# Two transformer blocks: engine programs as explicit lists of stages, with some products and the epsilon moved to VectorE

### What is the reference?

```python
x = x + g_msa * attn(modulate(ln(x), sh_msa, sc_msa))
x = x + g_mlp * mlp(modulate(ln(x), sh_mlp, sc_mlp))     # ln: (x-mu)*rsqrt(var+1e-6)
# block 0: causal attention over the 32 tokens, 16 heads of 9; silu MLP, 144 -> 576 -> 144
# block 1: attention among the 16 heads of each single token, gelu MLP:
attn = jax.nn.softmax(jnp.einsum('nthd,ntkd->nthk', q * scale, k), axis=-1)
out  = jnp.einsum('nthk,ntkd->nthd', attn, v)
```

### Which lines change?

`turn` and `pipeline` go. Each of the four compute engines gets one explicit list of calls, a stage and a tile each, so the order differs from tile to tile. The lists interleave tiles otherwise than fixed lags did, and 56 filler matmuls stand where 54 stood. Many `freed` waits go; in their place some explicit waits stand in the lists. Of the products, VectorE takes whole pieces of 4 heads in one instruction: for scores pieces 2 and 3 of tiles 0 and 7; for values pieces 0 and 1 of tiles 0 and 7 and piece 0 of tiles 1 to 6. The epsilon is added by VectorE (`variance_eps`) for every norm, and each piece has a semaphore of its own. For the last tile three stages use other PSUM banks.

```diff
             def inverse_root(t, i):
-                pool.wait_ge(S[f"var{i}"], t + 1)
-                nc.gpsimd.tensor_tensor(ve[i][:], mv[i][:, 1:2], epst[:], ALU.add).then_inc(S[f"pool_ve{i}"], 1)
-                pool.wait_ge(S[f"pool_ve{i}"], t + 1)
+                pool.wait_ge(S[f"ve{i}"], t + 1)
                 nc.gpsimd.tensor_tensor(rstd[i][:], ve[i][:], mhalf[:], ALU.pow).then_inc(S[f"rstd{i}"], 1)
...
+            def variance_eps(t, i):
+                dve.wait_ge(S[f"var{i}"], t + 1)
+                nc.vector.tensor_scalar_add(ve[i][:], mv[i][:, 1:2], EPS).then_inc(S[f"ve{i}"], 1)
...
+            def score_products(t, piece):
+                dve.wait_ge(S["act_qkv"], t + 1)
+                head_scores(nc.vector, t, slice(piece * HG, (piece + 1) * HG)).then_inc(S[f"pq{piece}"], 1)
+
+            def value_products(t, piece):
+                dve.wait_ge(S["act_p1"], t + 1)
+                head_values(nc.vector, t, slice(piece * HG, (piece + 1) * HG)).then_inc(S[f"pa{piece}"], 1)
...
+        def third_norm_bank(t):
+            return bank_a if t == LAST else bank_f
+        def up1_banks(t):
+            return bank_b if t == LAST else bank_f, bank_s[:, LAST - t] if t >= LAST - 1 else bank_e
+        def project1_bank(t):
+            return bank_c if t == LAST else bank_f
...
-            def turn(i, have):
-                if have(4):
-                    t = i - 4
-                    score_products(t, 0)
...
-            pipeline(pool, turn)
+            score_products(6, 0)
+            score_products(6, 2)
+            score_products(6, 3)
+            score_products(6, 1)
+            value_products(6, 1)
+            inverse_root(7, 2)
+            value_products(6, 2)
+            value_products(6, 3)
+            inverse_root(5, 3)
+            score_products(7, 0)
+            score_products(7, 1)
+            value_products(7, 3)
+            value_products(7, 2)
+            inverse_root(6, 3)
+            inverse_root(7, 3)
...
```

More of the change, by code:

```diff
@@ L418, in _ @@
-            pipeline(pool, turn)
+                    last = head_values(nc.gpsimd, t, slice(h, h + HP))
+                last.then_inc(S[f"pa{piece}"], 1)
+            inverse_root(0, 0)
+            rest_of_setup()
+            inverse_root(1, 0)
+            inverse_root(2, 0)
+            inverse_root(0, 1)
+            inverse_root(3, 0)
+            inverse_root(0, 2)
+            inverse_root(1, 1)
+            inverse_root(4, 0)
+            score_products(0, 1)
+            score_products(0, 0)
@@ new lines, in _ @@
+            exp_causal(0)
+            copy_queries(1)
+            copy_probs(0)
+            copy_context(0)
+            spread_keys(1)
+            spread_values(1)
+            copy_norm(0, 1)
+            modulation(1)
+            copy_norm(2, 0)
+            tanh_hidden(0)
+            exp_causal(1)
+            copy_queries(2)
+            copy_probs(1)
+            spread_keys(2)
+            copy_context(1)
+            spread_values(2)
+            copy_norm(3, 0)
+            copy_norm(0, 2)
@@ new lines, in _ @@
+            copy_qkv(0)
+            copy_norm(1, 1)
+            spread_values(3)
+            exp_causal(2)
+            tanh_hidden(1)
+            spread_keys(3)
+            copy_probs(2)
+            copy_queries(3)
+            exp_heads(0)
+            copy_context(2)
+            copy_norm(4, 0)
+            copy_norm(1, 2)
+            copy_qkv(1)
+            copy_norm(2, 1)
+            exp_causal(3)
+            spread_keys(4)
+            tanh_hidden(2)
+            spread_values(4)
@@ new lines, in _ @@
+            copy_probs(3)
+            copy_queries(4)
+            exp_heads(1)
+            copy_context(3)
+            copy_norm(5, 0)
+            copy_queries(5)
+            copy_norm(2, 2)
+            exp_causal(4)
+            spread_keys(5)
+            copy_qkv(2)
+            copy_norm(3, 1)
+            copy_norm(0, 3)
+            tanh_hidden(3)
+            gelu_hidden(0)
+            copy_probs(4)
+            spread_values(5)
+            exp_heads(2)
+            copy_context(4)
@@ new lines, in _ @@
+            copy_norm(6, 0)
+            copy_norm(3, 2)
+            exp_causal(5)
+            copy_qkv(3)
+            copy_norm(4, 1)
+            copy_norm(1, 3)
+            copy_queries(6)
+            spread_keys(6)
+            tanh_hidden(4)
+            gelu_hidden(1)
+            copy_probs(5)
+            spread_values(6)
+            exp_heads(3)
+            copy_norm(7, 0)
+            copy_context(5)
+            copy_norm(4, 2)
+            copy_queries(7)
+            copy_qkv(4)
@@ new lines, in _ @@
+            copy_norm(5, 1)
+            tanh_hidden(5)
+            exp_causal(6)
+            spread_keys(7)
+            copy_probs(6)
+            spread_values(7)
+            copy_norm(2, 3)
+            copy_context(6)
+            exp_heads(4)
+            gelu_hidden(2)
+            copy_norm(5, 2)
+            copy_qkv(5)
+            copy_norm(6, 1)
+            exp_causal(7)
+            copy_norm(3, 3)
+            tanh_hidden(6)
+            gelu_hidden(3)
+            copy_probs(7)
@@ new lines, in _ @@
+            exp_heads(5)
+            copy_context(7)
+            copy_norm(6, 2)
+            copy_qkv(6)
+            copy_norm(7, 1)
+            tanh_hidden(7)
+            copy_norm(4, 3)
+            exp_heads(6)
+            gelu_hidden(4)
+            copy_norm(7, 2)
+            copy_qkv(7)
+            exp_heads(7)
+            copy_norm(5, 3)
+            gelu_hidden(5)
+            copy_norm(6, 3)
+            gelu_hidden(6)
+            copy_norm(7, 3)
+            gelu_hidden(7)
@@ new lines, in _ @@
+            variance(2, 0)
+            causal_sum_inverse(0)
+            variance_eps(2, 0)
+            causal_context(0)
+            gate(0, 0)
+            residual(0, 0)
+            statistics(0, 1)
+            variance(0, 1)
+            variance_eps(0, 1)
+            centre(0, 1)
+            centre(2, 0)
+            modulate(0, 1)
+            modulate(2, 0)
+            statistics(3, 0)
+            variance(3, 0)
+            halve_w2()
+            dve.wait_ge(S["var0"], 4)
+            statistics(4, 0)
@@ new lines, in _ @@
+            centre(3, 0)
+            variance_eps(3, 0)
+            causal_max(1)
+            causal_shift(1)
+            silu_hidden(0)
+            modulate(3, 0)
+            gate(0, 1)
+            dve.wait_ge(S["xm0"], 4)
+            variance(4, 0)
+            causal_sum_inverse(1)
+            residual(0, 1)
+            causal_context(1)
+            statistics(0, 2)
+            variance(0, 2)
+            variance_eps(0, 2)
+            centre(0, 2)
+            variance_eps(4, 0)
@@ new lines, in _ @@
+            modulate(0, 2)
+            statistics(5, 0)
+            gate(1, 0)
+            residual(1, 0)
+            statistics(1, 1)
+            variance(1, 1)
+            variance_eps(1, 1)
+            centre(1, 1)
+            causal_max(2)
+            modulate(1, 1)
+            causal_shift(2)
+            centre(4, 0)
+            score_products(0, 2)
+            modulate(4, 0)
+            score_products(0, 3)
+            sum_scores(0, 2)
+            sum_scores(0, 1)
+            silu_hidden(1)
@@ new lines, in _ @@
+            sum_scores(0, 3)
+            sum_scores(0, 0)
+            heads_max(0, 0)
+            variance(5, 0)
+            heads_shift(0)
+            gate(1, 1)
+            variance_eps(5, 0)
+            residual(1, 1)
+            causal_sum_inverse(2)
+            statistics(1, 2)
+            variance(1, 2)
+            causal_context(2)
+            variance_eps(1, 2)
+            centre(1, 2)
+            causal_max(3)
+            modulate(1, 2)
+            value_products(0, 0)
@@ new lines, in _ @@
+            value_products(0, 1)
+            gate(2, 0)
+            residual(2, 0)
+            heads_sum(0)
+            statistics(2, 1)
+            causal_shift(3)
+            variance(2, 1)
+            heads_sum_inverse(0)
+            variance_eps(2, 1)
+            centre(2, 1)
+            sum_values(0, 3)
+            modulate(2, 1)
+            sum_values(0, 1)
+            sum_values(0, 0)
+            sum_values(0, 2)
+            heads_context(0, 2)
+            centre(5, 0)
+            heads_to_rows(0)
@@ new lines, in _ @@
+            sum_scores(1, 1)
+            features_to_rows(0)
+            sum_scores(1, 0)
+            silu_hidden(2)
+            sum_scores(1, 3)
+            sum_scores(1, 2)
+            modulate(5, 0)
+            heads_max(1, 2)
+            gate(0, 2)
+            heads_shift(1)
+            causal_sum_inverse(3)
+            gate(2, 1)
+            causal_context(3)
+            residual(2, 1)
+            residual(0, 2)
+            statistics(2, 2)
+            statistics(0, 3)
+            variance(2, 2)
@@ new lines, in _ @@
+            statistics(6, 0)
```

(353 more changed lines are left out.)

542 lines of the change are left out of this document (220 added, 322 removed), and 2 rows, old and new, of the table S.

### What does the profiler show before the change?

One profiled execution on the slowest core, in us unless ns is written; L12 is line 12 of the kernel. 1 busy time (PEld: TensorE's weight loads), 2 busy tenths in 40 slices (PEclk: granted clock), 3 DMA queues, 4 the chain that ended last, 5 costly groups with the idle time before them and its releaser, 6 DMA issues.

```text
span 196.9 us, 5670 instructions
## 1 busy us (share of the span) xinstructions
PE 170.1 (86%) x2230; PEld 126.4 (64%) x2230; DVE 138.8 (70%) x382; ACT 85.4 (43%) x195; POOL 121.3 (62%) x215
## 2 busy tenths in 40 slices
PE   7997975988978888999999999999678889669974
PEld 2363363974863775789689688968548746347652
DVE  6432227146878998898998999889897986766411
ACT  3134154155355355655757565574525413432010
POOL 4310101113969969977995995899499499776100
PEclk9999699699999999999999999999999999966999
DMA  6941554999993000000000000000000000000000
GB/s 173 244 183 26 135 139 141 240 267 224 230 232 64 3 0 3 3 2 3 15 3 0 18 3 0 5 20 0 5 15 0 3 0 15 5 15 0 0 15 18
DMA packets 8477, 12.16 MB, mean 62 GB/s; under 512 B 1538, under 2 KB 7170, under 8 KB 8450
## 3 DMA queue, kind: packets, MB, share of 16 engines
q1 hardware_dynamic: 8196, 11.73, 24.2%
q10 hardware_dynamic: 254, 0.07, 0.1%
HBM read 10.98 MB, written 0.81 MB: 60 GB/s over the span
## 4 chain that ended last, share of the span: by engine, by line
PE 59%; POOL 18%; DVE 13%; issue 5%; ACT 4%; POOLq 0%; DVEq 0%
POOL pa L246 10%; PE bank_f L992 7%; PE bank_b L992 7%; PE bank_a L920 6%; POOL pq L238 5%; PE bank_f L1009 4%; PE bank_e L1018 3%; DVE s L673 3%; PE bank_f L1030 3%; PE bank_e L1009 3%; PE bank_e L992 2%; POOL rstd L367 2%; PE bank_a L854 2%; PE bank_f L848 2%; PE bank_s L904 2%
## 5 line engine op out<-in xcount | busy, mean ns | idle before, releaser
L246 POOL TENSOR_TENSOR pa<-P,QKV 128x288 f32<-128x288 f32 x64 | 48.9, 792 | 1.5 <-ACT P L503 1.5
L238 POOL TENSOR_TENSOR pq<-QKV 128x288 f32<-128x288 f32 x64 | 46.3, 763 | 1.0 <-ACT QKV L499 1.0
L365 POOL TENSOR_TENSOR ve<-mv,epst 128x1 f32<-128x1 f32 x32 | 6.5, 202 | 60.1 <-DVE mv L604 60.1
L697 DVE TENSOR_REDUCE bank_d<-pa 128x36 f32<-128x576 f32 x32 | 24.0, 749 | 5.0 <-POOL pa L246 5.0
L673 DVE TENSOR_REDUCE s<-pq 128x64 f32<-128x576 f32 x32 | 22.7, 741 | 2.4 <-POOL pq L238 2.3
L367 POOL TENSOR_TENSOR rstd<-ve,mhalf 128x1 f32<-128x1 f32 x32 | 17.9, 560 | 2.5
L613 DVE SCALAR_TENSOR_TENSOR bank_d<-X,mv,MOD 128x144 f32<-128x144 f32 x32 | 12.1, 394 | 7.0 <-ACT MOD L437 5.8
L992 PE MATMUL bank_f<-xmT,w1m 128*128 128x128 f32 x64 | 13.6, 297 | 1.1 <-ACT xmT L445 1.1
L992 PE MATMUL bank_b<-xmT,w1m 128*128 128x128 f32 x64 | 13.8, 300 | 0.7 <-ACT xmT L445 0.5
L1009 PE MATMUL bank_f<-w,hT 128*128 128x144 f32 (+1 forms) x80 | 11.8, 295 | 2.4 <-DVE X L635 2.4
L622 DVE SCALAR_TENSOR_TENSOR xm<-bank_d,rstd,MOD 128x144 f32<-128x144 f32 x32 | 10.2, 344 | 4.7 <-POOL rstd L367 3.8
(11 more groups left out here) (134 smaller groups left out, 388.4 us busy)
## 6 DMA issues: line engine op xcount, KB each, us to landing
MOD<-kept SPq DMA_DIRECT2D x16, 216.0 KB, 5.8
MOD<-kept SPq DMA_DIRECT2D x16, 108.0 KB, 3.6
MOD<-kept SPq DMA_DIRECT2D x24, 54.0 KB, 3.3
wa<-in_wa SPq DMA_DIRECT2D x4, 270.0 KB, 5.1
w<-in_dn SPq DMA_DIRECT2D x2, 360.0 KB, 6.5
w1m<-in_up SPq DMA_DIRECT2D x2, 288.0 KB, 5.5
out<-X SPq DMA_DIRECT2D x8, 72.0 KB, 1.6
X<-in_x SPq DMA_DIRECT2D x1, 432.0 KB, 6.3
```

Of the source, the lines that this page charges most:

```text
L238: return engine.tensor_tensor(pq[:, hs], q.unsqueeze(2).broadcast_to([P, n, H, HD]), k.unsqueeze(1).broadcast_to([P, n, H, HD]), ALU.mult)
L246: return engine.tensor_tensor(pa[:, hs], p.unsqueeze(2).broadcast_to([P, n, HD, H]), v.unsqueeze(1).broadcast_to([P, n, HD, H]), ALU.mult)
L697: nc.vector.tensor_reduce(o1[:, hs], pa[:, hs], axis=AX.X, op=ALU.add).then_inc(S["dve_o1"], 1)
```

### What were the times without the change?

| | us |
|---|---|
| measured, median of 3 (range) | 196.97 (196.58 to 199.09) |
| the profiled execution's own time / its span | 198.72 / 196.9 |
| TensorE matmuls busy | 170.1 (86%) |
| VectorE busy | 138.8 (70%) |
| GpSimd busy | 121.3 (62%) |
| ScalarE busy | 85.4 (43%) |

### Did it help?

New time over old: 0.9475, so faster.

The changed kernel takes 187.01 us (median of 4 runs, 185.81 to 188.08) against 196.83 us before: the ratio is 0.9475, with a 95% interval of 0.9373 to 0.9577. The two profiled executions lie further apart (198.72 us before, 185.81 us after) than the medians do, since each kernel's executions spread over 2 to 3 us; about 3 us of the 12.9 us between their spans are that spread.

A forecast was written before the change was run, and what follows sets the result against it. TensorE was taken to bound the middle, attention over heads with GpSimd's products both ends. Gains at tiles 0, 5, 6 and 7, plus epsilon and earlier stages, summed to 13 us, less 1 us for stalls: 185 us, range 177 to 192 us.

The forecast's parts named there:

- Stages that may start earlier give about 1 us with the epsilon: Whole kernel: epsilon moved to VectorE and stages that may start earlier together give about 1 us.
- TensorE's clock: From 170 to 180 us: TensorE busy only 6.12 us, its clock falling to 0.71; no term in the sum.
- In the middle nothing is gained; VectorE goes to 16.9 us a tile, just under TensorE's 17.2 us: Filled middle: TensorE repeats the chain every 17.2 us; VectorE rises from about 15.9 to 16.9 us; no gain.
- A stall of VectorE of 2 us a tile ends at 197 us: Six tiles: VectorE becomes the limit, giving back 12 us; chances 0.10 within 2%, 0.06 slower by over 2%.
- A product costs VectorE 0.75 us, and GpSimd loses 22 us of products: 14 moved pieces: 0.75 us each on VectorE, taken from its reduction; GpSimd loses about 22 us.
- Halving tile 7's scores gives 2.7 us, its values as much: Last tile: sharing halves the 5.79 us of scores, about 2.7 us after hand-overs; values give about as much.
- Tile 0's scores and values give 2 us each: Start of the kernel: sharing tile 0's score and value products gives 2 us each.
- GpSimd's 6.5 us: Epsilon work of the norms: GpSimd loses 6.5 us, VectorE gains 2 to 3 us.

### Why the time was right and the reasons mostly were not

The forecast was 185 us, within 177 to 192 us; measured were 187.01 us. The direction and the size held. The sum behind them did not: it gave 12.4 us to the sharing of products between GpSimd and VectorE (less 1 us for stalls) and 1 us to the order and the epsilon. That the total came out near is in part luck: the sharing brought far less than its terms and the order far more.

**The main cause.** The gain of 9.8 us has two halves that depend on each other. The new order of the stages alone, with every product on GpSimd, gives 4.8 us (191.93 against 196.68 us). Sharing the products gives the other 4.9 us, but only on top of the new order: in the old order the same 14 pieces on VectorE cost 5.8 us (202.45 us). I had argued from GpSimd's time on the chain and had taken the lists for a detail.

**"Stages that may start earlier give about 1 us with the epsilon": mis-sized.** Tile 0's first residual starts at 22.86 instead of 30.88 us, 8.0 us earlier, before any product over heads. In the old program block 1's modulation product and six filler matmuls (4.2 us) stood ahead of tile 1's transpose, and tile 1's first stages ahead of tile 0's next step; the product and the fillers did nothing for tile 0. Moving only the first stages of TensorE and ScalarE in the old kernel, with three fillers fewer, brought every later tile 4.2 us forward in the trace and 1.9 us in the medians. Such rows were in the chain of the profile before, and I had not read them.

**TensorE's clock: seen, and given no term.** The prediction named the clock of 0.71 from 170 to 180 us and left it out of its sum. In the same execution of the kernel before the granted clock was also at or near the lower of its two levels (1.2 of 2.4 GHz) twice ahead of tile 0's QKV copy: 0.50 from 20.75 to 23.4 us, in which the six fillers stand, and 0.56 from 34 to 37.9 us. From 10 to 20 us TensorE had been busy for 8.43 us there, and for 9.62 us in the changed kernel, whose clock was 1.00 up to 120 us. Pieces of the chain that ended last show the price; first the kernel before, each row 16 matmuls of one tile's hidden layer:

```profile
34.17 3.66 PE bank_b L992 x16
...
134.34 1.98 PE bank_b L992 x16
...
176.46 3.75 PE bank_f L992 x16
...
189.02 2.02 PE bank_f L992 x16
```

and the changed kernel, where the four QKV matmuls of one tile met its own low stretch (1.65 us for tile 0's):

```profile
27.86 2.02 PE bank_b L1376 x16
...
38.44 1.65 PE bank_e L1398 x4
...
134.87 3.21 PE bank_e L1398 x4
```

By these rows the low clock lengthened the chain by about 3.4 us before, and by another 1.2 us at the fillers (six took 2.67 us there, five took 1.19 us at the end), and by 1.6 us in the changed kernel. So some 3 us of the 12.9 us between the two profiled spans may be the clock, part of them in the 8.0 us above. This is an estimate; no run isolates the clock. It is not only these two executions: the mean clock was 0.956 to 0.974 in every one of the kernel before that was timed beside the experiments, and 0.973 to 0.987 in the changed kernel's four.

**"In the middle nothing is gained; VectorE goes to 16.9 us a tile, just under TensorE's 17.2 us": wrong in the old order, and too low in the new one.** I compared busy times, but a program in a fixed order needs every link of its chain. With only value piece 0 of tiles 1 to 6 on VectorE and the old turns kept, a turn took 18.1 us and the kernel 201.79 us, though VectorE was busy for just 18.2 of 20 us. The 1.01 us of the product lay between a norm's statistics and the variance that GpSimd waits for, and behind it stood GpSimd's value products and the next norm's power: the turn grew by nearly the whole product, so the links over VectorE and GpSimd had next to no slack beside TensorE's 17.2 us. In the new lists other stages stand around the product, and the six pieces pay: with them back on GpSimd the kernel takes 192.21 us, 5.2 us more. 1.5 us of that stand between tile 2's and tile 7's QKV copies (83.2 against 84.7 us).

**"A stall of VectorE of 2 us a tile ends at 197 us": the right danger.** It is what happens when the sharing comes without the new order; the time then was 202.45 us, above the 197 to 201 us I gave it.

**"A product costs VectorE 0.75 us, and GpSimd loses 22 us of products": the first true only beside an idle GpSimd, the second mis-sized.** In the changed kernel the ten value products took 1.01 us each on average, and GpSimd's rose from 0.79 to 0.88 us and its score products from 0.76 to 0.82 us, so that its products fell by 13.9 us (95.2 to 81.3) and not by 22.

**"Halving tile 7's scores gives 2.7 us, its values as much": mis-sized.** From tile 7's QKV copy to its exponents the changed kernel takes 7.3 us, the one before 9.0 us. The new order with nothing shared takes 8.3 us, so the sharing has 1.0 us of these 1.7 us. VectorE, which must also sum all four pieces and do other tiles' residuals, became the link that ended last: in the changed kernel its two score products and four sums, with two short steps of other tiles between them, fill 155.2 to 160.5 us. With the ends shared but the middle not, that stretch is 8.3 us too, as with nothing shared: VectorE had waited for GpSimd's last values of tile 6 and began its first score product 1.9 us after the copy had ended (0.3 us in the changed kernel). From the exponents to the end of the span it is 23.8 us before, 22.4 us in the changed kernel and 23.2 us with the new order alone: 0.8 us for the values. With the middle shared and the ends not the kernel takes 191.69 us, so the ends are worth 4.7 us in the medians.

**"Tile 0's scores and values give 2 us each": not found.** From tile 0's QKV copy to tile 2's both kernels take 31.0 us. In the new order it is 32.2 us with nothing shared and 31.6 us with the ends shared.

**The epsilon.** GpSimd's 6.5 us went and VectorE got 4.5 us, not the 2 to 3 us forecast. With the epsilon back on GpSimd the ratio to the kernel before is 0.9466, against 0.9475; no effect can be told from this.

**What stays open.** In the new order neither the ends nor the middle alone moves the time, and both together move it by 4.9 us. The traces show one half of the reason: with the middle pieces on GpSimd its values of tile 6 are late, VectorE starts tile 7's products late, and sharing these brings nothing up to the exponents. The other half, why the middle alone brings nothing, is not shown: its 2 us between tile 2's and tile 7's copies are there (82.4 against 85.0 us with nothing shared), and before and behind them its profiled execution took 2.7 us longer than the one with nothing shared, part of it at a low clock. Whether another place in the old turns would have made the sharing pay wasn't tried beyond two places, both slower by 5 to 6 us.

### What carries over to other kernels?

When two engines are both near full, moving work from the third to one of them is not judged by busy sums: find the place in the instruction order where the moved piece will stand, and ask which link waits behind it. Look first at what stands ahead of the first tile's steps in each engine's program (fillers, constants for later stages): time won there is kept by every tile. Read the granted clock along the chain too, before an early lead is put down to the order alone. And test a change of order and a change of placement apart; here one was worth 5 us, the other minus 6 us, and the two together 10 us.

### What did the hardware show that was not expected?

VectorE and GpSimd slow each other when both multiply two SBUF operands. In the run with only the sharing, VectorE's two score products of tile 7 began at 173.34 us, as GpSimd's four ended (173.58 us). The timelines of the two engines:

```profile
173.34 1.52 DVE L238 TENSOR_TENSOR pq<-QKV 128x576 f32<-128x576 f32 x2
...
170.67 2.91 POOL L238 TENSOR_TENSOR pq<-QKV 128x288 f32<-128x288 f32 x4 [0.34 <-ACT QKV L510]
```

In the changed kernel the same instructions overlap:

```profile
155.20 1.12 DVE L243 TENSOR_TENSOR pq<-QKV 128x576 f32<-128x576 f32 x1
...
157.12 1.15 DVE L243 TENSOR_TENSOR pq<-QKV 128x576 f32<-128x576 f32 x1
...
154.94 3.94 POOL L243 TENSOR_TENSOR pq<-QKV 128x288 f32<-128x288 f32 x4 [1.76 <-ACT QKV L532]
```

VectorE's product goes from 0.76 to 1.12 and 1.15 us, GpSimd's four from 2.91 to 3.94 us; VectorE's reductions, which read one SBUF operand, stay at 0.73 to 0.75 us in all traces. The Trainium skill ("SBUF — State Buffer", section "SBUF: two separate sides") says that a VectorE instruction with two SBUF inputs and a GpSimd instruction that reads SBUF take turns at a shared port pair, each for its whole length. The trace agrees in that both lose and the reductions don't. It does not fit turns for the whole recorded length: apart the two take 1.52 + 2.91 = 4.43 us, and together they ran in 3.94 us. That is all that was gained by running them at once, 0.5 us.
